# Values of a pair of heads ahead of the next pair's scores, and moved splits and norms, in an eight-core Flamingo block

### What is the reference?

```python
x = x + tanh(g_xattn[0]) * L0_xattn(layernorm(x), ctx)       # 8 heads of 64, 8 batches, 100 x 361 scores
x = x + tanh(g_ffn[0])   * L0_ffn(layernorm(x))              # a recurrent cell over the 8 batches
x = x + tanh(g_xattn[1]) * L1_xattn(ctx, layernorm(x), mask) # 4 heads, keys of context and latents
x = x + tanh(g_ffn[1])   * L1_ffn(layernorm(x))              # 32 experts, top 4, and a shared one

def L0_xattn(x, context):
    q, k, v = x @ Wq, context @ Wk, context @ Wv
    attn = softmax(q k^T * 64 ** -0.5)
    return (attn v) @ Wo + bo
```

### What does the change do?

`values0(p)` now stands ahead of `score0(p + 1)` in TensorE's queue. In round 0 the block `("v", 1, 0)` moves from ahead of pair 2's scores to the end of pair 1. On ScalarE and VectorE the splits of the first expert weights move to other pairs of round 7, with two of their buffers exchanged in place. The norms and bias additions of batches 2 and 3 move to later pairs of rounds 0 to 2.

```diff
-        w_parts = [in_parts(0), in_parts(1)]
+        w_parts = [in_parts(1), in_parts(0)][::-1]
...
             if b == 0:
                 first[1].append(second[1].pop(0))
+                second[1].append(first[2].pop(0))
...
                 for key in around0(p, 0):
                     beside(key)
+                values0(p)
                 if p + 1 < HEADS0 // 2:
                     score0(p + 1)
-                values0(p)
...
-                if p == HEADS0 // 2 - 1:
+                if b == NB - 1 and c == 1:
+                    weights_high(0)
+                if b == NB - 1 and c == 3:
                     weights_high(2)
...
                     exps(2 * p + 3)
+                if b == NB - 1 and c == 2:
+                    weights_high(1)
                 for key in around0(p, 1):
...
-                if b == NB - 1 and c in (1, 2):
-                    weights_high(c - 1)
...
+            def standardise_next(n):
+                dve.wait_ge(rs0, n + 1)
+                standardise(XN0[:, n % 2, :], X[:, n, :], 0, n).then_inc(xn0, 1)
...
-                if c in (1, 2) and ahead:
-                    n = b + 1 + c
+                if ahead and c in ((1, 3) if b == 0 else (1, 2)):
+                    n = b + (2 if c == 1 else 3)
                     dve.wait_ge(ld_xrest, 16)
                     stats(X[:, n, :], 0, n, st0)
-                if c >= 2 and ahead:
-                    n = b + c
-                    dve.wait_ge(rs0, n + 1)
-                    standardise(XN0[:, n % 2, :], X[:, n, :], 0, n).then_inc(xn0, 1)
-                    put_bias(n)
+                if c == 3 and b == 0:
+                    standardise_next(2)
+                if c == 0 and b == 1:
+                    standardise_next(3)
+                if c >= 2 and ahead and b:
+                    standardise_next(b + c)
+                    put_bias(b + c)
+                if c == 3 and b == 1:
+                    put_bias(2)
+                if c == 1 and b == 2:
+                    put_bias(3)
...
-                if b == NB - 1 and c == 2:
-                    weights_low(0)
-                    weights_low(1)
+                if b == NB - 1 and c in (1, 2):
+                    weights_low(c - 1)
```

### What did one profiled run look like?

One profiled execution on the slowest core, in us unless ns is written; L12 is line 12 of the kernel. 1 busy time (PEld: TensorE's weight loads), 2 busy tenths in 40 slices (PEclk: granted clock), 3 DMA queues, 4 the chain that ended last, 5 costly groups with the idle time before them and its releaser, 6 DMA issues.

```text
span 292.6 us, 5515 instructions; the slowest of 8 cores (288.8 to 292.6 us)
## 1 busy us (share of the span) xinstructions
PE 276.9 (95%) x2078; PEld 219.1 (75%) x2078; DVE 180.9 (62%) x425; ACT 147.2 (50%) x374; POOL 55.7 (19%) x73
## 2 busy tenths in 40 slices
PE   6888989999999999999999999998899988999996
PEld 2467668879888888987988888777875655777774
DVE  4467597557676864777555664447744465976740
ACT  2555645554564565455556364548442252847430
POOL 2270701200170400132040040036340200000000
PEclk9999999999999999999999999999997799999999
DMA  6989472010000001000000000029160058284200
GB/s 146 263 200 344 188 237 84 2 51 2 0 28 25 4 0 53 0 2 3 0 2 1 3 0 2 0 71 333 37 210 0 0 195 308 67 293 146 72 0 14
DMA packets 5763, 24.78 MB, mean 85 GB/s; under 512 B 885, under 2 KB 1314, under 8 KB 4458
## 3 DMA queue, kind: packets, MB, share of 16 engines
q1 hardware_dynamic: 5738, 24.44, 26.2%
HBM read 24.34 MB, written 0.10 MB: 84 GB/s over the span
## 4 chain that ended last, share of the span: by engine, by line
PE 79%; DVE 9%; issue 7%; ACT 3%; POOL 1%; POOLq 0%; DVEq 0%; ACTq 0%
PE bank L514 11%; PE bank L515 8%; PE bank L516 8%; PE bank L538 6%; PE bank L590 6%; PE bank L588 6%; PE bank L865 5%; PE bank L525 5%; PE bank L555 5%; PE bank L677 3%; DVE v L1183 2%; PE bank L628 2%; PE bank L627 2%; PE bank L616 2%; PE bank L617 2%
## 5 line engine op out<-in xcount | busy, mean ns | idle before, releaser
L919 ACT ACTIVATE P<-bank,nmax 100x361 f32<-100x361 f32 x64 | 35.5, 560 | 43.9 <-DVE nmax L1155 43.9
L387 POOL TENSOR_TENSOR RS<-MV,nhalf 100x1 f32<-100x1 f32 x18 | 10.2, 569 | 163.5 <-DVE MV L1116 157.3
L1155 DVE TENSOR_REDUCE nmax<-bank 100x1 f32<-100x361 f32 x64 | 31.0, 526 | 5.9 <-PE bank L555 5.8
L1161 DVE COPY PTs<-bank 128x300 f32<-128x300 f32 x32 | 14.9, 466 | 23.5 <-PE bank L525 22.3
L1123 DVE TENSOR_TENSOR kT0L<-bank,kT0H 128x362 fp32r<-128x362 f32 x32 | 17.1, 534 | 19.8 <-ACT kT0H L899 19.7
L1232 DVE TENSOR_TENSOR wL<-w_raw,wH 128x1024 fp32r<-128x1024 f32 x18 | 21.5, 1220 | 11.4 <-ACT wH L899 8.6
L538 PE MATMUL bank<-PTs,v 128*64 128x100 f32 (+1 forms) x384 | 23.6, 257 | 4.0 <-DVE PTs L1161 2.6
L538 PEld LDWEIGHTS bank<-PTs,v 128*64 128x64 f32 (+1 forms) x384 | 17.4, 136 | 12.7 <-issue 8.4
L590 PE MATMUL bank<-cell,WF 128*128 128x100 f32 x168 | 25.6, 275 | 0.0
L588 PE MATMUL bank<-xT,WF 128*128 128x100 f32 x168 | 25.3, 273 | 0.0
L525 PE MATMUL bank<-ident,P 100*128 100x100 f32 x192 | 22.6, 251 | 1.1 <-ACT P L919 0.9
(11 more groups left out here) (231 smaller groups left out, 648.8 us busy)
## 6 DMA issues: line engine op xcount, KB each, us to landing
w_raw<-in_wmoe SPq DMA_DIRECT2D x5, 1536.0 KB, 8.4
w_raw<-in_wmoe SPq DMA_DIRECT2D x4, 1024.0 KB, 10.4
cT<-in_ctx_t SPq DMA_DIRECT2D x8, 362.0 KB, 6.2
WF<-in_wffn SPq DMA_DIRECT2D x1, 2048.0 KB, 21.1
w_raw<-in_wmoe SPq DMA_DIRECT2D x4, 512.0 KB, 4.3
w_raw<-in_w SPq DMA_DIRECT2D x6, 256.0 KB, 6.8
Wlat<-in_wlat SPq DMA_DIRECT2D x1, 768.0 KB, 10.9
X<-in_x SPq DMA_DIRECT2D x1, 600.0 KB
```

The lines of the kernel that those rows point to most:

```text
L919: act.activation(P[:, g % 3, 0:L], SBANK[g % AHEAD][0:S, 0:L], ACT.Exp, bias=nmax[:, g:g + 1], accum_out=esum[:, g:g + 1]).then_inc(expd, 1)
L1155: dve.tensor_reduce(nmax[:, g:g + 1], SBANK[g % AHEAD][0:S, 0:L], AX.X, ALU.max, negate=True).then_inc(maxed, 1)
```

### What were the times without the change?

| what | before |
|---|---|
| time, median of 3 runs | 294.49 us |
| the profiled execution, its own time | 294.55 us |
| its span, slowest core | 292.6 us |
| spans of the eight cores | 288.8 to 292.6 us |
| mean granted TensorE clock of the cores | 0.987 to 1.0 |
| TensorE busy | 276.9 us (95%) |
| VectorE busy | 180.9 us (62%) |
| ScalarE busy | 147.2 us (50%) |
| GpSimd busy | 55.7 us (19%) |

### What was predicted before the run?

TensorE was taken as the bound in the attention rounds, so holes in its queue are paid in full. The sum 6.8 - 2.3 + 1.0 = 5.5 us more gave 300.0 us, range 296.8 to 302.6.

### What happened to the run time?

Change in run time: +4.5%.

The kernel after the change takes 309.14 us (median of its executions), the kernel before 295.72 us on the same chips. The ratio is 1.045, with a 95% interval from 1.0409 to 1.0491, so the change costs 13.4 us.

A forecast was written before the change was run, and what follows sets the result against it.

The forecast's parts named there:

- The hole in the first pair of each round: TensorE, first pair per round: values wait for VectorE's copy of v's third block, unfilled; 0.85 us per round, 6.8 over eight.
- The waits in the other pairs: Moves give back 2.3 of 2.6 us waits for turned-P copies; short fillers elsewhere and round 7 add 1 us.
- The moved norm: Moving norms and splits was to give back about 2.3 us of TensorE's waits for VectorE's copy of the turned P.
- The granted clock: From 212 to 230 us the clock falls to 0.83; holes might keep it up, worth 3 us, towards 294.8 us.
- The wait for P and the later exponentials: Moved v block fills the 0.9 us wait, opens about as much in round 0's pair 2; scores 0.74 us later, covered.

### Why was the prediction wrong?

The main cause is the order of the values and the scores on TensorE. With that edit alone in the kernel before, it took 312.36 us, 16.9 us more. With everything else of the change and the old order it took 295.58 us, the time of before. The other edits make the new order some 3 us cheaper (312.36 against 309.14 us) and bring nothing by themselves.

The prediction was 300.0 us, slower, from a sum of 5.5 us: 6.8 us for a hole in each round, less 2.3 us of old waits, plus 1 us of new ones. The direction was right, and the measured cost is 13.4 us. Two steps failed: the new waits in the other pairs, and the moved norm with the clock behind it, which had no term. Point by point:

- **The hole in the first pair of each round, 6.8 us.** The mechanism held, and the size lies between 4.3 and 6.8 us. The values need the third block of v, and TensorE makes it right ahead of them; VectorE's copy takes 0.69 us. The scores of the next pair used to fill that time. After the change there are eight waits for v, 6.4 us in all. With the scores put back first in only these eight pairs of the kernel after, it took 302.36 us, 6.8 us less. With the values put first in only these pairs of the kernel before, it took 300.62 us, 4.3 us more (3.0 to 5.6). The seventh round, in which this hole is the only new one, is 0.64 us longer, or 5.1 us for eight.
- **The waits in the other pairs: 2.3 us given back and 1 us new.** This step failed: it forecast 1.3 us less in all, and the waits grew by 2.6 us. The giving back was right: with the new order taken back and the rest of the change kept, none of the old waits for the copies of the turned P was left. But I sized the new ones by a guess, one microsecond for 24 pairs, without comparing the two times in any pair but the first. The kernel after has 13 such waits, 5.7 us in all, where before there were four of 3.1 us; with the order alone changed they are 8.9 us. The last pair of the fifth round shows the reason. Before, VectorE's copy of the turned P started 1.04 us behind the turning and ScalarE's 1.38 us behind it, and the values followed at 2.14 us with no wait, since the scores stood in between. Now the values wait 0.74 us. The scores had hidden late copies in many pairs, and the list of waits of the kernel before could not show them, since nothing had waited. The second part is that VectorE's copy itself comes later, 1.66 us behind the turning.
- **The moved norm.** The sum had no term for it; the prediction took the moved norms and splits for a gain only. In round 1 TensorE now waits 2.7 us for the normed batch 3, which VectorE makes only behind a low part of a key block, a bias addition and the statistics of the context. With the slower clock behind it, below, that is some 4.5 us. With that norm moved ahead of these pieces of work the kernel took 304.91 and 306.16 us instead of 309.14 us, and the wait and the fall of the clock were gone.
- **The granted clock.** The prediction named it only as a way by which the change might cost nothing: the clock fell to 0.83 from 212 to 230 us, and holes in TensorE's work might keep it up and give back 3 us. They did not. The late fall came all the same, 0.87 from 236 to 262 us (26 x 0.13 = 3.4 us against 3.1 us before), and an early one was added. In the kernel after, the clock granted from 44 to 60 us is 0.89 on seven cores and 0.79 on one, where it was 1.00: 16 x 0.11 = 1.8 us on the slowest core. A stretch below 1.00 is one in which the clock was at the lower of its two levels, 1.2 GHz, for a part of it: products that took 0.28 us take 0.41 us just after the 2.7 us of idling. In the kernel with the old order and the rest of the change, 11 unused products in that hole kept the clock at 1.00 on all eight cores, and the time against the kernel before fell from a ratio of 1.0003 to 0.9927. Without them the clock fell on seven of the eight cores; why the eighth kept it is open. The Trainium skill's page "TensorE: Matmul & The Clock Gate", section "What's actually happening", says that a gate sets the array's clock by how busy TensorE has lately been, and to one of those two levels; these rows agree.
- **The wait for P and the later exponentials.** The moved v block was to fill the 0.9 us wait for P and open another of that size in the next pair: the wait for P is now 0.6 us in two, and the values of the third pair of round 0 wait 0.66 us for the copy of the turned P. That the maxima and exponentials come later was to cost nothing. They show in no wait for P from round 2 on, but they are not free: in five pairs of rounds 2 to 5 VectorE's copy of the turned P starts 0.6 to 0.9 us later behind the turning than before, and the waits for it in these five sum to 2.3 us. With the order alone changed, four of the five are as late. In the last pair of the fifth round the delay runs from the maxima over the exponentials and ScalarE's copy of a key block into VectorE's queue: the last copy ends 2.13 us behind the turning instead of 1.79 us, some 0.34 of the 0.74 us.

The sum as measured on the slowest cores: 6.4 us for v, 5.7 - 3.1 = 2.6 us for the copies of P, -0.3 us for P, 2.7 us for the norm and 1.8 us for the early fall of the clock. That is 13.2 us, against 13.7 us between the two spans. It is a sum of idle times, and the net cost of the holes for v is 0.14 us less each, 1.1 us in all, and the late fall of the clock 0.3 us more than before, so some 1.3 us of the 13.7 us are in no row that I can name.

### What carries over to other kernels?

When two pieces of work on a full engine change places, ask for every repetition what the piece that now comes first waits for and what still stands in front of it. The old list of waits is silent on what was hidden: compare the end of each producer with the new start of its consumer, pair by pair, and ask whether what now comes later delays that producer in turn. A producer moved within another engine's queue needs the same look, since work that is ready stands behind work that is not; and an idle stretch of some microseconds on TensorE should be counted with the slower clock that may follow it.

### What did the runs show of the hardware?

The clock can fall in a hole or after it, and the cores of one execution differ. In the kernel after, each core idled 2.66 us for the same normed batch. On core 0 products of 0.28 us still ran at 49.86 us, half a microsecond behind the hole, and the mean granted clock was 0.57 from 50 to 54 us; on core 2 the fast products went on for a microsecond; on core 6 the granted clock was already 0.75 from 46 to 48 us, inside the hole, and the first products behind it were slow. With the order alone changed, waits of 1.31 and 1.72 us in round 0 had slow products behind them on some cores, and none on core 1. Holes of 0.8 us, once a round, with shorter ones in between, did not lower it: from 60 to 200 us the kernel after has 1.00 throughout.

Useless products can pay: 11 of them, 2.73 us on TensorE in a hole of that length, took 1.7 us by the medians, and 2.2 us by the ratios to the kernel before, off a kernel that otherwise did the same work.
